# First stacks loaded span by span during the projections, first span normalised on VectorE, shift in two rows of the stack

## The diff under test

`load_stacks` is split into `load_rows` (one half of one stack, any columns) and `load_shifts`. In `project`, SyncE's queue now loads group 0's stacks during the projections: behind each store of span g (from the second span on) come three loads of 512 columns of span g - 1. The columns of the last span are loaded at the start of `attend` on semaphore `late`, which the scores wait for at the thirteenth key tile. ScalarE's queue no longer loads. The single shift (a per-partition bias of the exponential) becomes a shift per head in two rows of the `qst` stack: VectorE forms a bound from three spans' maxima, a matmul with `all_ones` (now 512 columns) spreads it, VectorE splits it into two rows, four stores write it to `shifts` and two loads bring it back at the end of `project`. The four stores of zeros (`none`) are gone. Span 0 is normalised on VectorE, spans 1 to 3 remain on GpSimd.

```diff
 LOADED = 2 * 7 * 16
-def load_stacks(k, eng, slot, g, arrived, halves=(0, 1)):
+def load_rows(k, eng, slot, g, j, which, columns, arrived):
     heads = lambda a: a.rearrange("(g p j d) t -> g j d p t", p=PAIRS, j=2, d=HD)
+    row, plan = (0, (0, 0, 1)) if which == "qst" else (1, (0, 1, 0))
+    for i, piece in enumerate(plan):
+        at = HALF * j + HD * i
+        eng.dma_start(k[which][at:at + HD, slot, :, columns].bitcast(F32), heads(k["pieces"][row, piece])[g, j][:, :, columns]).then_inc(arrived, 16)
+
+
+def load_shifts(k, eng, slot, g, j, arrived):
+
     shifts = k["shifts"].rearrange("i (g p j) t -> g j i p t", p=PAIRS, j=2)
-    for j in halves:
-        for which, row, plan in (("qst", 0, (0, 0, 1)), ("kst", 1, (0, 1, 0))):
-            for i, piece in enumerate(plan):
-                at = HALF * j + HD * i
-                eng.dma_start(k[which][at:at + HD, slot, :, :].bitcast(F32), heads(k["pieces"][row, piece])[g, j]).then_inc(arrived, 16)
-        at = HALF * j + ROWS
-        eng.dma_start(k["qst"][at:at + 2, slot, :, :].bitcast(F32), shifts[g, j]).then_inc(arrived, 16)
-
-
+    at = HALF * j + ROWS
+    eng.dma_start(k["qst"][at:at + 2, slot, :, :].bitcast(F32), shifts[g, j]).then_inc(arrived, 16)
+
+
+def load_stacks(k, eng, slot, g, arrived):
+
+    for j in range(2):
+        for which in ("qst", "kst"):
+            load_rows(k, eng, slot, g, j, which, slice(0, L), arrived)
+        load_shifts(k, eng, slot, g, j, arrived)
+
+
+STACKS = ((0, "qst"), (0, "kst"), (1, "qst"), (1, "kst"))
+LAST = slice(L - SPAN, L)
 PIECES = tuple((x_part, w_part, q) for x_part, w_part in ((0, 0), (0, 1), (1, 0)) for q in range(DH))
 QKVG = 3 * D + E
...
         q_psum, first_ready, second_ready, peaks_ready = (sem(n) for n in ("q_psum", "first_ready", "second_ready", "peaks_ready"))
         v_psum, v_taken, lg_ready, ex_ready = (sem(n) for n in ("v_psum", "v_taken", "lg_ready", "ex_ready"))
         piece_out = [sem(f"piece_out{o}") for o in range(4)]
-        none_out, arrived, own, by_head_ready, bound_psum, stats_ready = (
-            sem(n) for n in ("none_out", "arrived", "own", "by_head_ready", "bound_psum", "stats_ready"))
+        xn_first, rows_psum, rows_ready, rows_out, arrived, own, by_head_ready, bound_psum, stats_ready = (
+            sem(n) for n in ("xn_first", "rows_psum", "rows_ready", "rows_out", "arrived", "own", "by_head_ready", "bound_psum", "stats_ready"))
         def blocks(block):
             x1v = k["x1"].rearrange("(b j p) d -> p b j d", p=P, j=NT)
-
-            def stacked(eng, half):
-
-                for o in (0, 2):
-                    eng.wait_ge(piece_out[o], 16 * G)
-                eng.wait_ge(none_out, 16 * G)
-                load_stacks(k, eng, 0, 0, arrived, (half,))
             @block.sync
             def _(sp):
                 for g in range(G):
                     sp.dma_start(acc[:, 4 * g:4 * g + 4, :], x1v[:, bass.ds(b, 1), 4 * g:4 * g + 4, :].rearrange("p b j d -> p (b j) d")).then_inc(x_in[g], 16)
                 for g in range(G):
-                    sp.dma_start(k["shifts"][:, :, g * SPAN:(g + 1) * SPAN].rearrange("i h t -> (i h) t"), k["none"][:]).then_inc(none_out, 16)
-                for g in range(G):
                     for i, o in enumerate(ORDER):
                         sp.wait_ge(second_ready, 4 * g + i + 1)
                         sp.dma_start(k["pieces"][o // 2, :, (o % 2) * P:(o % 2 + 1) * P, g * SPAN:(g + 1) * SPAN].rearrange("i p t -> p i t"),
                                      piece[:, o, :, :].bitcast(F32)).then_inc(piece_out[o], 16)
-                stacked(sp, 0)
-                for o in (1, 3):
+                        if g:
+                            j, which = STACKS[i]
+                            sp.wait_ge(piece_out[0 if which == "qst" else 2], 16 * g)
+                            load_rows(k, sp, 0, 0, j, which, slice((g - 1) * SPAN, g * SPAN), arrived)
+                    if g == G - 1:
+                        sp.wait_ge(rows_ready, 2)
+                        for c in range(G):
+                            sp.dma_start(k["shifts"][:, :, c * SPAN:(c + 1) * SPAN].rearrange("i h t -> h i t"), rows[:].bitcast(F32)).then_inc(rows_out, 16)
+                sp.wait_ge(rows_out, 16 * G)
+                for j in range(2):
+                    load_shifts(k, sp, 0, 0, j, arrived)
+                for o in range(4):
                     sp.wait_ge(piece_out[o], 16 * G)
-                sp.wait_ge(arrived, LOADED)
+                sp.wait_ge(arrived, 16 * ((G - 1) * 12 + 2))
             @block.gpsimd
             def _(pool):
...
                                                       stats[:, 1, t:t + 1], ALU.subtract, ALU.mult)
                     ins.then_inc(xn_ready, 1)
-                for g in range(G):
+                for g in range(1, G):
                     normalise(g)
             @block.tensor
             def _(pe):
                 def turn(g):
-                    pe.wait_ge(xn_ready, g + 1)
+                    pe.wait_ge(xn_ready, g) if g else pe.wait_ge(xn_first, 1)
                     if g >= 2:
                         pe.wait_ge(x_second, DH * (g - 1))
                     for m in range(DH):
...
                         n = 4 * g + i
                         if i == 1 and g + 1 < G:
                             turn(g + 1)
+                        if g == G - 1 and i == 2:
+                            pe.wait_ge(by_head_ready, 1)
+                            nc.tensor.matmul(xT_ps[0:HEADS, 0, 0, :], by_head[:], k["all_ones"][:], start=True, stop=True).then_inc(rows_psum, 1)
                         if n >= 2:
                             pe.wait_ge(second_ready, n - 1)
                         for y, (x_part, w_part, q) in enumerate(PIECES):
...
                                                    start=(y == 0), stop=(y == len(PIECES) - 1))
                         ins.then_inc(v_psum, 1)
-                pe.wait_ge(by_head_ready, 1)
+                pe.wait_ge(by_head_ready, 2)
                 pe.wait_ge(second_ready, 4 * G)
-                nc.tensor.matmul(q_ps[:, 0, 0:HEADS], k["all_ones"][:], by_head[:], start=True, stop=True).then_inc(bound_psum, 1)
+                nc.tensor.matmul(q_ps[:, 0, 0:HEADS], k["all_ones"][:, 0:P], by_head[:], start=True, stop=True).then_inc(bound_psum, 1)
             @block.scalar
             def _(act):
...
                         nc.scalar.copy(values[:, t, :, 0:HD], v_ps[:, t % 2, 0:D].rearrange("p (h d) -> p h d", d=HD))
                         nc.scalar.copy(raw[:, t, :], v_ps[:, t % 2, D:D + E]).then_inc(v_taken, 1)
                 weights_of_experts(G - 1)
-                stacked(act, 1)
             @block.vector
             def _(vec):
...
                     then(nc.vector.scalar_tensor_tensor(out=share[:, at, :], in0=rank[:, at, :], scalar=TOP_K - 0.5, in1=pr[:, at, :],
                                                         op0=ALU.is_lt, op1=ALU.mult))
+                def bounds(spans):
+
+                    vec.wait_ge(peaks_ready, 4 * spans)
+                    then(nc.vector.tensor_reduce(wide[:], peaks[:, 0:spans, :].rearrange("p g o -> p o g"), AX.X, ALU.max))
+                    then(nc.vector.tensor_tensor(both[:], wide[:, 0:2], wide[:, 2:4], ALU.mult))
+                    if spans == G:
+                        vec.wait_ge(rows_psum, 1)
+                    for m in range(DH):
+                        ins = nc.vector.tensor_scalar(by_head[:, 8 * m:8 * m + 8], k["member"][:, 0:8], both[:, m:m + 1], None, ALU.mult)
+                    ins.then_inc(by_head_ready, 1)
+
+                vec.wait_ge(stats_ready, 2)
+                vec.wait_ge(x_in[0], 16)
+                for t in range(4):
+                    ins = nc.vector.tensor_scalar(xn[:, 0, t, :], acc[:, t, :], stats[:, 0, t:t + 1], stats[:, 1, t:t + 1], ALU.subtract, ALU.mult)
+                ins.then_inc(xn_first, 1)
                 second_pieces(0)
                 for g in range(G):
                     for i, o in enumerate(ORDER):
...
                                                 apply_absolute_value=True).then_inc(peaks_ready, 1)
                         if i == 1 and g + 1 < G:
                             second_pieces(g + 1)
+                        if g == G - 1 and i == 0:
+                            bounds(G - 1)
+                        if g == G - 1 and i == 2:
+                            vec.wait_ge(rows_psum, 1)
+                            nc.vector.tensor_scalar(rows[:, 0, :], xT_ps[0:HEADS, 0, 0, :], -1.0, None, ALU.mult).then_inc(rows_ready, 1)
+                            vec.wait_ge(rows_ready, 1)
+                            nc.vector.scalar_tensor_tensor(out=rows[:, 1, :], in0=xT_ps[0:HEADS, 0, 0, :], scalar=-1.0, in1=rows[:, 0, :].bitcast(F32),
+                                                           op0=ALU.mult, op1=ALU.subtract).then_inc(rows_ready, 1)
                         if i == 3 and g:
                             rank_experts(g - 1)
```

(28 more changed lines are left out.)

## What the kernel has to compute

```python
# x: (4, 2048, 256) f32
x = x + recurrence(layernorm(x))          # gated error-driven scan over 2048 steps, then layernorm and Wo
h = layernorm(x)
qkv = (h @ W_qkv + b_qkv).reshape(B, S, 3, 16, 16)     # 16 heads of 16
q, k, v = qkv[:, :, 0], qkv[:, :, 1], qkv[:, :, 2]
attn = softmax(einsum('bqhd,bkhd->bhqk', q, k) / sqrt(16))
attn_out = einsum('bhqk,bkhd->bqhd', attn, v)
gate = softmax(h @ W_gate + b_gate)       # 8 experts, top 2 kept as weights
moe_out = sum over experts of (h @ W_experts[e] + b_experts[e]) * combine[e]
x = x + attn_out + moe_out                # the FFN stage sees h for x: it is layernormed before
```

## Where the time went without the edit

| | before |
|---|---|
| median of 3 runs | 3123.53 us (3120.01 to 3132.81) |
| profiled execution | 3120.06 us, span 3118.4 us |
| PE / DVE / ACT / POOL busy | 88% / 38% / 80% / 12% |
| exponential, ACT L1076 | 2048 of 1116 ns, 2086.3 us |
| score matmul, PE L1016 | 4096 of 447 ns |
| first PE work of `attend`, L1056 | 4 times, idle before it 123.1 us in all, released at L615 |
| first pass of `normalise`, POOL L718 | 64 of 1232 ns, 77.1 us |
| stack loads, `qst<-pieces`, `kst<-pieces` | 256 KB each |
| piece stores, `pieces<-pr_piece` | 64 of 512 KB, 2.7 us to landing |

### Profiler output for the unedited kernel

How to read it: one execution, slowest core, us unless ns; L and a number is a source line. 1 busy time by engine, 2 the same in 40 slices (tenths; PEclk the granted TensorE clock), 3 DMA queues, 4 the chain that set the end, 5 groups by cost and what they waited for, 6 DMA issues and landing times. The chain is left out here.

```text
span 3118.4 us, 50140 instructions
## 1 busy us (share of the span) xinstructions
PE 2731.4 (88%) x17688; PEld 1288.3 (41%) x17688; DVE 1171.3 (38%) x2455; ACT 2498.5 (80%) x3171; POOL 368.3 (12%) x598
## 2 busy tenths in 40 slices
PE   5888867559999997599999974999999759999999
PEld 3677766423333334233333333333333243333333
DVE  7777777622222223322222224222222252222222
ACT  2577761359999995499999963999999729999998
POOL 0477744300000002000000020000000110000000
PEclk9999988779999998799999987999999879999999
DMA  3000006470312003803030027130300163213000
GB/s 112 4 0 0 0 32 202 144 98 1 52 16 37 1 15 113 142 3 52 1 52 1 15 72 157 28 52 1 52 1 11 49 152 60 35 19 52 1 8 21
DMA packets 67166, 145.38 MB, mean 47 GB/s; under 512 B 7440, under 2 KB 33296, under 8 KB 60688
## 3 DMA queue, kind: packets, MB, share of 16 engines
q1 hardware_dynamic: 65784, 136.20, 20.2%
q10 hardware_dynamic: 1176, 6.42, 1.7%
HBM read 91.15 MB, written 51.45 MB: 46 GB/s over the span
## 5 line engine op out<-in xcount | busy, mean ns | idle before, releaser
L1076 ACT ACTIVATE att_probs<-att_s_ps,shift 128x1024 f32<-128x1024 f32 x2048 | 2086.3, 1116 | 196.3 <-PE att_s_ps L1016 196.3
L1027 PE MATMUL att_pv_ps<-att_probs,values 128*17 128x512 f32 x8192 | 981.6, 596 | 0.4
L1016 PE MATMUL att_s_ps<-qst,kst 50*128 50x512 f32 x4096 | 757.8, 447 | 1.4 <-ACT att_probs L1076 1.4
L1111 DVE TENSOR_TENSOR att_biased<-att_x_ps,att_bpair 128x512 f32<-128x512 f32 x256 | 177.0, 691 | 1515.1 <-PE att_x_ps L1051 1515.1
L1016 PEld LDWEIGHTS att_s_ps<-qst,kst 50*128 50x128 f32 x4096 | 328.3, 185 | 624.6 <-ACT att_probs L1076 436.4
L1051 PE MATMUL att_x_ps<-att_wp,xt 128*128 128x512 f32 x1536 | 498.5, 433 | 12.6 <-DVE att_wp L1087 12.6
L1027 PEld LDWEIGHTS att_pv_ps<-att_probs,values 128*17 128x17 f32 x8192 | 185.8, 95 | 485.0 <-issue 319.6
L1051 PEld LDWEIGHTS att_x_ps<-att_wp,xt 128*128 128x128 f32 x1536 | 249.7, 189 | 223.3 <-issue 185.1
L325 PE MATMUL sweep_pred<-state,wr 128*128 128x128 f32 x2048 | 270.3, 287 | 46.5 <-DVE state L310 27.7
L718 POOL TENSOR_SCALAR pr_xn<-acc,pr_stats 128x256 f32<-128x256 f32 x64 | 77.1, 1232 | 1874.5 <-ACT pr_stats L773 1857.7
L325 PEld LDWEIGHTS sweep_pred<-state,wr 128*128 128x128 f32 x2048 | 246.5, 197 | 70.9 <-DVE state L310 50.8
(11 more groups left out here) (141 smaller groups left out, 1183.5 us busy)
## 6 DMA issues: line engine op xcount, KB each, us to landing
pieces<-pr_piece SPq DMA_DIRECT2D x64, 512.0 KB, 2.7
qst<-pieces SPq DMA_DIRECT2D x84, 256.0 KB
kst<-pieces SPq DMA_DIRECT2D x84, 256.0 KB
xy<-in_x SPq DMA_DIRECT2D x16, 512.0 KB, 7.9
proj_x<-in_x SPq DMA_DIRECT2D x16, 512.0 KB, 4.5
x<-proj_x SPq DMA_DIRECT2D x16, 512.0 KB, 3.0
acc<-x SPq DMA_DIRECT2D x16, 512.0 KB, 5.8
att_wpair<-in_wexp SPq DMA_DIRECT2D x16, 512.0 KB, 25.2
```

Source lines behind the costliest of these rows:

```text
L1016: ins = nc.tensor.matmul(s_ps[:, u % BANKS, h, :], kst[rows, g % 2, pair, kt * P:(kt + 1) * P], qst[rows, g % 2, pair, it * SPAN:(it + 1) ...
L1027: ins = nc.tensor.matmul(pv_ps[32 * h:32 * h + VC, :], values[:, kt, g * GH + h, :], probs[:, (2 * key + h // 2) % SLOTS_OF_PROBS, h % 2, ...
L1076: nc.scalar.activation(probs[:, u % SLOTS_OF_PROBS, :, :], s_ps[:, u % BANKS, :, :], ACT.Exp, bias=k["shift"][:], scale=HD ** -0.5).then_i ...
L1111: nc.vector.tensor_tensor(biased[:], x_ps[:], bpair[:, g % 2, :], ALU.add).then_inc(x_taken, 1)
```

## Timing with the edit

The kernel now needs 2.3% less time.

The changed kernel takes 3051.51 us in the median (3047.03 to 3059.09, 4 runs) against 3123.65 us before (4 runs): a ratio of 0.9773, 95% interval 0.9756 to 0.9791, 72 us less. A ratio is formed over the single runs, and so isn't exactly the quotient of the two medians. The profiled execution of the changed kernel took 3059.09 us and its span is 3057.4 us; it is the slowest of its four runs, and 11 us of that lie ahead of the batches, in the recurrence and its projection, which the change doesn't touch (ScalarE's first table load of `project` starts at 575.0 us instead of 564.0). So the stages are compared batch by batch.

What follows compares the result with a forecast made beforehand. The prediction took the seam between projections and attention to be bound by DMA. Its terms, 19 + 3.2 - 2, gave about 20 us a batch, 80 us in four: 3043 us, with a range of 3022 to 3070 us.

Steps and rivals of the forecast that it cites:

- Main cause: Seam between projections and attention: moving three quarters of the stack loads under the projections starts attention 19 us earlier a batch.
- Transfers end last, narrowly: End of the projections: transfers end at about 1271 us, VectorE near 1269 us, and attention starts near 1275 us.
- 6.5 us of stack loads left over at the end: End of the projections: 13 us of DMA time are free, so about 6.5 us of loading runs past the last stores.
- The three quarters: Stack loads moved under the projections: three quarters of some 26 us of DMA work, 19.5 us.
- the trip of the shift rows to DRAM and back: Behind the leftover loads, before attention: shift rows written to DRAM and read back, estimated at 3 us more.
- Last span's loads inside attention cost nothing: Start of attention: the last span's loads have twelve key tiles to land in, and cost nothing.
- Extra work in the last span, 2 us: Last span of the projections: the extra matmul and VectorE work give back about 2 us.
- 3.2 us a batch from normalising span 0 on VectorE: Start of each batch: four VectorE passes take 1.7 us instead of GpSimd's 4.9, 3.2 us less on the path.
- the prediction's fear that 2 KB rows would cost twice: Stack loads: 2 KB rows take 39 us of DMA instead of 19.5, hold up stores, give 3125 us; slower 0.03.

## Afterwards

### Why the time fell by 72 us, and where the prediction was right

**Main cause: right.** The prediction said that the stack loads at the end of the projections hold attention back and that moving them brings attention forward by about 19 us a batch. In the second batch the stretch from the last value matmul to attention's first matmul fell from 34.5 to 14.6 us, 19.9 us less; from its table load to the next the second batch fell from 637.9 to 620.2 us. With only the loads put back to the end, in their long rows, and everything else of the change kept, the kernel took 3126.07 us against 3124.37 us before, and 3051.51 us with the change: how the stacks are loaded is the gain. How much of it is the place and how much the shorter rows wasn't separated. An estimate from the packet records of the last section: a batch's stack loads took 25.8 us of the 16 engines in rows of 8 KB and would take about 16.5 us in rows of 2 KB, so short rows alone could bring at most some 9 of the 20 us.

**Transfers end last, narrowly: right, but two errors of the sum nearly cancelled.** It expected the transfers 2 us behind VectorE. They ended about 1 us behind it: the two loads of the shift rows are issued from 1257.70 to 1258.23 us and waited for 3.1 us more, to about 1261.3 us, and VectorE's ranking ends at 1260.5 us. But it expected 6.5 us of stack loads left over at the end because the DMA engines would be full, and there is no such rest: the engines are busy for 0.88 of the time from 1223.5 to 1255 us, and the last packet of loads and shift stores has ended by about 1257.3 us, before the loads of the shift rows are issued. The three quarters had been priced at 19.5 us of DMA time and took about 12, as the last section shows. On the other side the trip of the shift rows to DRAM and back, put at 3 us, took 7.5 us (1253.76 to 1261.3), and it ends last. Attention then starts about 5 us behind it, not 4; before the change it was 4.8 us (1289.3 to 1294.12).

**Last span's loads inside attention cost nothing: nearly right.** From the first matmul to the third group of exponentials it took 12.0 us before (1294.12 to 1306.15) and 12.6 us after (1266.41 to 1279.02), 0.6 us more. With these loads also placed ahead of attention the kernel took 3066.73 us, 15 us more.

**Extra work in the last span, 2 us: right, a little low.** From the first transposes to the end of the value matmuls the second batch took 46.2 us before (1213.48 to 1259.65) and 48.8 us after (1203.05 to 1251.81), 2.6 us more. TensorE waits 2.3 us for VectorE's bound and then runs the spreading matmul for 1.03 us.

**3.2 us a batch from normalising span 0 on VectorE: wrong.** The term took the durations rightly (four passes in 1.38 us instead of 4.9) and took TensorE's transposes as following them. In the second batch VectorE ends at 1200.23 us. One weight load of TensorE follows at once, at 1200.29, but the first transpose starts at 1203.05; in the third batch the gap is 3.8 us, in the fourth 4.2. The transposes' row names no producer, only "issue". Only in the first batch, which comes straight from the code above the loop, the transposes too start within 0.1 us of VectorE's end. Counted from ScalarE's table load, the first transposes move from 6.6 to 5.8 us in the second batch, 7.0 to 7.5 in the third, 7.2 to 7.4 in the fourth. With span 0 put back on GpSimd the kernel took 3051.41 us, the same. What the trace shows in place of the producer is a transfer of instructions: a 16 KB packet on an instruction queue (q8) ends at 1201.58 us, and the transposes start 1.47 us behind it. The last section follows this through all runs. It fits a wait for code after the jump back to the head of the loop; no run varied it.

The sum of all four batches, from the traces before and after (means of a batch, us):

| stretch | before | after | change | forecast |
|---|---|---|---|---|
| table load to first transpose | 7.7 | 6.7 | -1.0 | -3.2 |
| to the end of the value matmuls | 46.3 | 48.7 | +2.4 | +2 |
| to attention's first matmul | 34.6 | 14.4 | -20.2 | -19 |
| to VectorE's last row of attention | 542.9 | 543.4 | +0.6 | 0 |
| to the next table load, or the end | 7.2 | 7.4 | +0.2 | 0 |

That is 18.0 us a batch, where the prediction had 20: 3043 us forecast, 3051.51 us measured, within its range. Most of what is missing is the normalisation, which gave 4.1 us in four batches (all of it in the first) instead of 12.8; the other terms were off by less and partly cancel.

**A gain that wasn't in the sum, and is none.** Without the bias operand the exponential falls from 1116 to 1030 ns, 2048 times: ScalarE is busy 154 us less. Attention itself didn't move. A stretch of 542.5 us from the start of the first batch's attention, before and then after (PE, PEld, DVE, ACT and POOL busy with counts, granted clock, DMA share, GB/s):

```profile
655.50:1198.00 542.50, 534.12 (x3521) 197.72 (x3521) 146.30 (x264) 521.55 (x512) 0.00 (x0) 0.99 0.18 27
```

```profile
644.50:1187.00 542.50, 534.87 (x3521) 193.64 (x3521) 145.74 (x262) 482.98 (x512) 0.00 (x0) 0.99 0.19 29
```

All 512 exponentials fit in both. TensorE is busy for 98% of the stretch (534.12 and 534.87 of 542.5 us) at a granted clock of 0.99, so it paces attention, and ScalarE only waits more. Dropping the bias in the kernel before, and nothing else, gave 1029 ns and 3124.04 us, no change. The Trainium skill, "ScalarE: Activation LUTs", section "What ACT_TABLE_LOAD costs", says that a per-partition pointer operand adds about 93 ns to an ACTIVATE compared with an immediate; the trace has 86 ns less without it, so it agrees within 7 ns.

### What to carry to other kernels

A transfer that has to end before a barrier costs there what no other work covers; here that was some 20 of its 26 us. Cut it along the order in which its data are made, put the parts behind the stores that feed them, and leave the part made last to the stage that needs it last. Before pricing a faster producer, look at whether its consumer starts when the producer ends or later for a reason of its own. An engine busy 80% of the span can lose 7% of its work without a microsecond of gain when another engine is busy 98% of the same stage.

### What the runs showed of the hardware that wasn't expected

The stack loads became cheaper by being cut. Before, a load brings rows of 8 KB, afterwards (group 0) rows of 2 KB. Queues of the page of the kernel with the loads put back to the end:

```profile
q1 hardware_dynamic: 65784, 136.20, 20.4%
q10 hardware_dynamic: 1176, 6.42, 1.4%
```

and of the changed kernel, where the same stacks are moved:

```profile
q1 hardware_dynamic: 73872, 142.63, 21.4%
q8 instruction: 131, 2.15, 0.3%
```

The two lines of the first, 21.8% of 3123.2 us, are 681 us of 16 engines' time; 21.4% of 3057.4 us is 654 us: some 27 us less in four batches. The packet records of the second batch show it closer. Before, the 392 packets of 8 KB from 1256 us on (384 of the stacks, 8 of the shift rows) took 1055 ns each in the mean, 25.8 us of the 16 engines. In the projections the 4096 packets of 2 KB of the stores took 21.7 us before; after, with 1152 packets of stack loads and 128 of the shift rows between them, it is 34.1 us. The added 1280 packets so took about 155 ns each, 12.4 us in all, where three quarters of the long rows had taken 19.4. So the prediction's fear that 2 KB rows would cost twice was the wrong way round. Why the 8 KB packets are so slow wasn't tried.

The stretch from one batch's attention to the next batch's first transposes has a TensorE idle time of about 16 us (1187.0 to 1203.05 us after), and a faster producer didn't shorten it. In the traces of all six kernels, the second to fourth batch, the first weight load follows the normalisation within 0.1 us, and the first transpose comes either with it (six times) or later (twelve times, by 0.4 to 4.3 us). In each of the twelve a 16 KB packet of the instruction queue q8 had ended 1.28 to 1.54 us ahead of that transpose; in the six it had ended 1.41 to 2.18 us ahead. In the first batches, where the packet had ended 3.8 us or more ahead, no transpose was late. In these traces the transposes so start with the later of the two, the normalised data or about 1.4 us behind the end of that packet. That the packet carries TensorE's own instructions is an inference from these times.
